# Loading a bias table in sixteen pieces and late expert weights in two, in a mixture-of-experts layer

### What does this kernel compute?

```python
x = layernorm(x + attention(x, w_qkv, w_out))            # (8, 512, 256)
probs = softmax(xf @ gate_w.T)                           # xf: 4096 tokens
_, idx = top_k(probs + gate_b, 6)
for W1, B1, W2, B2, W3, B3, c in experts:                # 16 experts, H = 176
    h = silu(xf @ W1.T + B1) * (xf @ W3.T + B3)
    y = y + c[:, None] * (h @ W2.T + B2)
z = silu(xf @ ws1.T + bs1) * (xf @ ws3.T + bs3) @ ws2.T + bs2
x = layernorm(x + y + z)
```

### Which lines change?

The bias table is loaded in 16 pieces of 176 KB, one in each block from 3 to 18, one expert's row a piece. Each late expert's weights are loaded in two pieces (columns 0 to 703, for the up projection, and 704 to 1215, for the down projection) in blocks 6m and 6m+1, each piece with a semaphore of its own, and each half of the split waits for its own piece. The blocks of the splits stay.

```diff
--- before.py
+++ after.py
@@ -176,11 +176,11 @@
 LATE_W = W_ITEMS - W_FRONT
 LATE_TURNS, END_TURNS = 2, 1
 LATE_W_AT = {6 * m + 4 + half: (m, half) for m in range(LATE_W) for half in range(2)}
-LATE_LOAD_AT = {6 * m: m for m in range(LATE_W)}
+LATE_LOAD_AT = {6 * m + half: (m, half) for m in range(LATE_W) for half in range(2)}
 LATE_CHECK = 4
 ON_PE = UNROLL * LATE_TURNS
-BIAS_LOADS = 4
-BIAS_LOAD_AT = {4 * n + 2: n for n in range(BIAS_LOADS)}
+BIAS_LOADS = 16
+BIAS_LOAD_AT = {n + 3: n for n in range(BIAS_LOADS)}
 END_LOADS = BLOCKS - LAST_BLOCKS - END_TURNS * UNROLL
 END_LOAD_AT = {END_LOADS + n: n for n in range(ST + 1)}
 END_SPLIT_AT = {END_LOADS + 7 + 2 * i: i for i in range(ST)}
@@ -487,7 +487,7 @@
         wt_hi = sem("wt_hi")
         wt_lo = sem("wt_lo")
         x1T_loaded = [sem(f"x1T_loaded{n}") for n in range(2)]
-        late_w_loaded = sem("late_w_loaded")
+        late_w_loaded = [sem(f"late_w_loaded{n}") for n in range(2)]
         late_w_hi = sem("late_w_hi")
         late_w_lo = sem("late_w_lo")
         x1T_hi_done = sem("x1T_hi_done")
@@ -1439,12 +1439,16 @@
                 nc.scalar.activation(y_sb[k % 4][:], y_ps[k % 2][:, 0:D], ACT.Copy,
                                      scale=combine[:, k:k + 1]).then_inc(y_out, 1)
 
-            def load_late_w(m):
+            def late_cols(half):
+                return slice(W2_AT * half, W_COLS if half else W2_AT)
+
+            def load_late_w(m, half):
                 if m == 0:
                     act.wait_ge(down_done, T1)
                 else:
                     act.wait_ge(late_w_lo, 2 * m)
-                act.dma_start(late_raw[:], we[W_ORDER[W_FRONT - ST + m]]).then_inc(late_w_loaded, 16)
+                cols = late_cols(half)
+                act.dma_start(late_raw[:, cols], we[W_ORDER[W_FRONT - ST + m], :, cols]).then_inc(late_w_loaded[half], 16)
 
             def load_biases(n):
                 rows = be.rearrange("(n e) u -> n (e u)", n=BIAS_LOADS)
@@ -1471,10 +1475,8 @@
                     if e == AFTER_SCATTER:
                         for n in range(2):
                             act.wait_ge(scattered[n], 16 * SCATTERS * (B // 2))
-                    act.wait_ge(late_w_loaded, 16 * (m + 1))
-                    copy(w_all[:, e, 0, 0:W2_AT], late_raw[:, 0:W2_AT]).then_inc(late_w_hi, 1)
-                else:
-                    copy(w_all[:, e, 0, W2_AT:W_COLS], late_raw[:, W2_AT:W_COLS]).then_inc(late_w_hi, 1)
+                act.wait_ge(late_w_loaded[half], 16 * (m + 1))
+                copy(w_all[:, e, 0, late_cols(half)], late_raw[:, late_cols(half)]).then_inc(late_w_hi, 1)
 
             def weigh_before(j0, adds, k, early):
                 turns = k // UNROLL
@@ -1503,7 +1505,7 @@
                             act.wait_ge(tab_loaded, 16 * BIAS_LOADS)
                         seed_biases(j0, k, experts[k])
                     if isinstance(j0, int) and j0 + k in LATE_LOAD_AT:
-                        load_late_w(LATE_LOAD_AT[j0 + k])
+                        load_late_w(*LATE_LOAD_AT[j0 + k])
                     if isinstance(j0, int) and j0 + k in BIAS_LOAD_AT:
                         load_biases(BIAS_LOAD_AT[j0 + k])
                     if isinstance(j0, int) and j0 + k in LATE_W_AT:
```

### What did one profiled run look like?

The page is one execution under the profiler, slowest core; times in us unless marked ns, Lnnn a source line. Parts: engine busy times, 40 slices in busy tenths (PEclk is TensorE's granted clock), DMA queues, the critical chain, the costliest instruction groups (busy, mean ns, idle before and its releaser), DMA issues.

```text
span 1073.7 us, 28012 instructions
## 1 busy us (share of the span) xinstructions
PE 990.1 (92%) x7534; PEld 790.3 (74%) x7535; DVE 811.7 (76%) x2622; ACT 734.6 (68%) x1859; POOL 752.8 (70%) x677
## 2 busy tenths in 40 slices
PE   8899999999999998889898999999999999999882
PEld 4545555556565554459888899999999999999871
DVE  8676878888888887848766777777777777777496
ACT  4477566676666666667445688888888888888545
POOL 4224448888888888877744677777777777777576
PEclk9899999999999999999999999999999999999986
DMA  6543244555555555467777987888887888788793
GB/s 185 164 120 105 80 144 148 185 160 174 169 167 167 167 164 188 130 199 242 249 233 210 211 133 131 133 132 132 132 132 131 134 133 134 134 134 175 194 380 130
DMA packets 134405, 176.28 MB, mean 164 GB/s; under 512 B 19328, under 2 KB 111536, under 8 KB 134064
## 3 DMA queue, kind: packets, MB, share of 16 engines
q1 hardware_dynamic: 88016, 105.83, 33.1%
q0 software_dynamic: 39024, 54.29, 28.9%
q10 hardware_dynamic: 7280, 15.11, 4.5%
HBM read 73.68 MB, written 78.17 MB: 141 GB/s over the span
## 4 chain that ended last, share of the span: by engine, by line
PE 69%; DVE 15%; ACT 5%; issue 5%; DMA 3%; POOL 1%; SPq 0%; ACTq 0%; POOLq 0%; DVEq 0%
PE psum L1116 17%; PE psum L838 11%; PE psum L1143 7%; PE psum L883 5%; PE psum L871 5%; PE psum L1146 4%; DVE rowmax L1623 4%; PE psum L852 4%; PE psum L1099 4%; PE psum L1129 2%; ACT probs L1239 2%; PE psum L1130 2%; PE psum L1080 2%; PE psum L858 2%; DMA z_d<-y_sb,tokens 2%
## 5 line engine op out<-in xcount | busy, mean ns | idle before, releaser
L1239 ACT ACTIVATE probs<-psum 128x512 f32<-128x512 f32 (+2 forms) x384 | 186.6, 531 | 118.4 <-PE psum L871 116.3
L1623 DVE TENSOR_REDUCE rowmax<-psum 128x1 f32<-128x512 f32 (+3 forms) x352 | 212.4, 633 | 54.3 <-PE psum L858 51.6
L2182 POOL DMA_INDIRECT xs_d<-x1p,index x192 | 205.7, 1071 | 51.9 <-issue 40.8
L1116 PE MATMUL psum<-we_hi_lo,xb_hi 128*128 x828 | 206.8, 332 | 0.0
L2254 POOL DMA_INDIRECT x_d<-y_sb,tokens x69 | 107.8, 1562 | 55.5 <-issue 31.3
L1970 DVE TENSOR_TENSOR hb<-psum,hb 128x176 f32<-128x176 f32 x207 | 70.6, 341 | 98.1 <-ACT hb L1420 95.8
L2094 POOL TENSOR_SCALAR_AFFINE_SELECT probs<-probs 128x512 f32<-128x512 f32 x128 | 87.3, 682 | 78.2 <-ACT probs L1239 75.9
L1116 PEld LDWEIGHTS psum<-we_hi_lo,xb_hi 128*128 128x128 f32 x828 | 137.4, 188 | 2.2 <-issue 0.2
L852 PE MATMUL psum<-stack_k,stack_q 96*128 96x256 bf16 (+3 forms) x512 | 128.5, 309 | 9.5 <-DVE rowmax L1623 3.1
L2254 POOL DMA_INDIRECT z_d<-y_sb,tokens x69 | 108.1, 1566 | 38.5 <-issue 26.4
L1116 PE MATMUL psum<-we_hi_lo,xb_lo 128*128 x414 | 133.9, 323 | 0.0
(11 more groups left out here) (227 smaller groups left out, 2592.2 us busy)
## 6 DMA issues: line engine op xcount, KB each, us to landing
xb<-xs_d SPq DMA_DIRECT2D x207, 138.0 KB
stack_q<-q_h SPq DMA_DIRECT2D x48, 128.0 KB
stack_k<-k_h SPq DMA_DIRECT2D x45, 128.0 KB
w_raw<-in_we SPq DMA_DIRECT2D x9, 608.0 KB, 4.4
xT_raw<-in_xT SPq DMA_DIRECT2D x9, 512.0 KB, 4.6
stack_q<-q_m SPq DMA_DIRECT2D x32, 128.0 KB
stack_k<-k_m SPq DMA_DIRECT2D x32, 128.0 KB
x_res<-in_x SPq DMA_DIRECT2D x8, 512.0 KB, 4.0
```

The lines of the kernel that those rows point to most:

```text
L1116: last = nc.tensor.matmul(uv, (xb_hi, xb_lo)[a][k % 2][:, d, :], w_flat[:, bass.ds(at + b * W_COLS + d * UP, UP)], start=False, stop=d == ...
L1239: nc.scalar.activation(probs[kt][:, heads[0]:heads[0] + n, :], st[f % ST_BANKS][:, 0:n * width].rearrange("p (h t) -> p h t", h=n), ACT.Ex ...
L1623: nc.vector.reduce_max(rowmax[gpar][:, heads[0]:heads[0] + n, qt], src, AX.X).then_inc(sm_free, 1)
L2182: nc.gpsimd.indirect_dma_start(out=xs_d[:, :], out_offset=bass.IndirectOffsetOnAxis(ap=index[tp][:, n:n + 1], axis=0), in_=x1p[tp][:, n // ...
```

### How long did it take before?

| | |
|---|---|
| time, median of 3 | 1072.71 us (1071.5 to 1073.32) |
| the profiled execution's own time | 1075.46 us |
| its span | 1073.7 us |
| busy: TensorE, VectorE, ScalarE, GpSimd | 990.1, 811.7, 734.6, 752.8 us |
| TensorE's granted clock, mean | 0.98 |
| bias table | 4 loads of 704 KB, issued 569.8 to 598.8 us, 4.3 to 8.8 us to landing |
| late weights | 4 loads of 608 KB, issued 566.1 to 610.3 us, 4.0 to 6.4 us to landing |
| bytes moved by DMA, 565 to 622 us | 11.55 MB |

### What was predicted before the run?

In the first 24 expert blocks TensorE sets the pace and loses time to transfers. Two thirds of its 4.2 us idle time was to come back: 1072.7 - 2.7 = 1070.0 us, range 1067.9 to 1072.6.

### What happened to the run time?

Run time stayed within half a per cent, down by 0.28%.

The kernel after took 1070.73 us (median of 19 runs) against 1073.94 us for the kernel before on the same chips (19 runs): ratio 0.9972, 95% interval 0.9961 to 0.9982, so 3.0 us faster, 1.9 to 4.2 us by the interval.

The account below looks back on a forecast made before the run.

Parts of the forecast that it names:

- Two gaps of 2.1 us, each under a long add into z_d, whose y_sb buffer ScalarE cannot refill: First 24 expert blocks: TensorE idles 2.1 + 2.1 us while adds into z_d take 8.70 and 7.41 us to land.
- 4.2 us can be had, and two thirds of it come back: First 24 blocks: of TensorE's 4.2 us idle, two thirds return, 2.7 us; all of it would give 1068.5 us.
- It is the largest demand of one block, 1312 KB against 530 KB, that has to fall: Weight and bias loads, first 24 blocks: one block's largest demand falls from 1312 to about 530 KB, so adds land sooner.
- Smaller packets would cost 2 to 4% of the stretch: Table loads: row pieces shrink from 5632 to 1408 bytes, costing some 2 to 4% more of the stretch's transfer time.
- 16 more issues on ScalarE, 5.4 us, mostly in idle time: ScalarE, first 24 blocks: 16 x 0.34 = 5.4 us of added issues, mostly inside its idle about 0.8 us a block.
- A steady demand could make most adds late, 1077 us: First 24 blocks: demand near the transfers' limit lands most adds later than 6.5 us, giving 1077 us; chance of slower 0.07.
- Nothing changes behind the written-out blocks: Blocks after the first 24, in the loop: the forecast's sum gave them no gain or loss.

### Why was the prediction right?

The prediction was 1070.0 us with a range of 1067.9 to 1072.6 us and a gain of 2.7 us; measured were 1070.73 us and a gain of 3.0 us (ratio 0.9972, interval 0.9961 to 0.9982). The main cause of the outcome is that the loads on ScalarE's queue, the bias table's above all, no longer hold back for so long the small transfers that the first 24 of the 207 blocks wait for: GpSimd's adds of result rows (from four y_sb buffers, into x1_d, z_d and y_d in turn; the profile writes x_d for x1_d), and the loads of block rows. TensorE stood for 4.55 us there before and for 1.16 us after, and these blocks took 55.69 us in place of 58.15 us. Two runs show that it is the loads. With all loads as before and ScalarE's later code moved exactly as far as the change moves it, the kernel took as long as before (ratio 1.0001) and TensorE still stood for 3.5 us. With 15/16 of the table's bytes left out, the same blocks took 52.37 us and TensorE stood for 0.12 us.

Point by point:

- *Two gaps of 2.1 us, each under a long add into z_d, whose y_sb buffer ScalarE cannot refill.* Right for the second gap, half right for the first. There ScalarE waited for the add into x_d, until 588.04 us, and TensorE itself for a load of block rows that landed at 588.46 us; the prediction had no wait for rows. Such waits of TensorE were 2.1 us in all in the kernel before, 2.1 and 1.1 us in two kernels with the old loads and moved code, and none in the kernel after. In the second gap the split of late weights, 0.78 us on ScalarE and 0.89 us on VectorE, came behind the add and before what TensorE waited for.
- *4.2 us can be had, and two thirds of it come back.* The first figure was too small: without the table's bytes the first 24 blocks are up to 5.8 us shorter, since waits short of a full stop cost too. The two thirds were not worked out from anything. Two thirds of 4.2 us and two fifths of 5.8 us happen to be nearly the same, so that the size came out is in part luck.
- *It is the largest demand of one block, 1312 KB against 530 KB, that has to fall.* This is the step that the runs do not bear out. With 16 pieces issued four at a time, in the blocks and amounts of the old loads, the first 24 blocks took 55.90 and 55.68 us in two kernels; with the pieces spread over blocks 3 to 18 and the weights whole, 55.69 and 55.04 us; with the old loads, 58.15, 57.23 and 57.93 us. So, in the traces, about 2.0 of 2.4 us come with the smaller pieces, and 0.4 us with the spreading. The timed runs agree that spreading adds little: side by side on one chip, with ScalarE's code equally long, the kernel took 1075.68 us in bursts and 1075.23 us spread. They are less sure that small pieces in bursts gain: ratio 0.9993 (0.9981 to 1.0004), where with the old loads and ScalarE's loop in the same place it was 1.0001 (0.9985 to 1.0017). Each trace is one execution, and two executions with the weights in pieces and the old table loads differed by 3.1 us in these blocks. And four issues in a row take 1.8 to 2.8 us of ScalarE, so the bursts in pieces are also drawn out by that much. That small pieces matter more than the spacing between blocks is therefore likely and not shown. Whole loads of weights were not to blame by themselves: with the table's bytes left out they stopped nothing.
- *Smaller packets would cost 2 to 4% of the stretch.* About right in size, and not seen in the time: the bulk queue's share went from 29.6 to 31.7%. The prediction counted them against the change, and the bursts in pieces speak for them as what helps. A packet of the table holds a DMA engine for 0.077 us in place of 0.28 us. The Trainium skill, DMA: Bandwidth & Descriptors, section "Queues, rings and completion order", says that a DMA engine takes its queues in turn and drains one packet of a queue before it goes on to the next, where a packet is typically 9 to 17 descriptors. The profile's packets of the table are single rows of one partition. If a packet in the page's sense holds as many such rows as before, an add's or a row's packet waits less behind small ones by that rule, which agrees with the two runs in bursts; that it is this turn-taking, and not something else about small pieces, no run here shows.
- *16 more issues on ScalarE, 5.4 us, mostly in idle time.* Too low: the 24 issues of the kernel after took 9.9 us, the 8 before 2.8 us, so 7.0 us more, since an issue close behind another took 0.45 us and more, and one 1.30 us. That most of it lies in idle time fits the gain, but no run separates it.
- *A steady demand could make most adds late, 1077 us.* This did not come: the profile gives the DMA engines as 1.10 and 1.12 busy at 585 to 589 and 605 to 609 us after the change, and TensorE worked for all of both stretches.
- *Nothing changes behind the written-out blocks* (the sum has no term for them). True for the kernel after (343.07 and 342.79 us for 167 blocks), by luck of its count of instructions. The prediction did not have this step among its risks. With the table in pieces alone the kernel was not faster (ratio 1.0016), because 12 more instructions on ScalarE made each of 14 turns of the loop 0.2 us longer, 2.7 us in all, which ate what the loads had given back. Twelve increments of an unused semaphore in the kernel before lengthened the turns as much (ratio 1.0026), and with four more instructions the table in pieces alone came to 0.9987.

How the gain divides between the two parts is only known roughly: with ScalarE's loop in places where it is not slowed, the table in pieces alone gave 0.9987 (0.9974 to 1.0001), the weights in pieces alone 0.9988 (0.9969 to 1.0006) and 0.9992 (0.9977 to 1.0008), both together 0.9972. That the weights in pieces help by themselves is likely and not shown: two kernels with the same loads took 54.74 and 57.80 us for the first 24 blocks.

### What carries over to other kernels?

Where small transfers on a tight path (here the adds, one into the same tensor every third block) share the DMA engines with bulk loads, try smaller pieces of the bulk first, before moving them about in time; the cost was 2 points of the DMA engines' time in that stretch here. Look at every small transfer that the pace-setting engine needs, and not only at those in the chain of waits: here loads of rows were as late as the adds. Any change of an engine's instruction count ahead of a hot loop can shift that loop's time by about as much as the change is worth (0.2 us a turn here, 2.7 us in all, against a gain of 3.0 us), so compare the loop's turn before and after, and where it differs though its code is the same, pad the code and time again before judging the change. An upper bound made by leaving work out has to be read in the stretch it is about, since leaving out one thing may remove another, as the reads of the expert numbers here.

### What did the runs show of the hardware?

- *The place of a loop's code.* Shifted by 0, 4 and 16 instructions, ScalarE's loop took 24.61 to 24.69 us a turn in seven kernels; shifted by 12, 24.86 to 24.90 us in three, whether the 12 were DMA issues or increments of a semaphore. Most of the added time is at the end of a turn: from the last copy of a bias to the next silu 1.49 to 1.51 us in the mean of 11 turns in the three, 1.27 to 1.31 us in the seven. The Trainium skill, Runtime: NRT & Kernel Launch, section "Instruction fetch mechanics", says that a taken branch to a page of code that is not resident has to fetch it by DMA first. That is not what is seen here: between 640 and 970 us, over 13 turns, the instruction queues of the kernel before moved a single packet, and two packets both in the slow kernel with 12 increments and in the fast one with 16. Why the place matters stays open.

```profile
q8 instruction: 1, 0.02, 0.0%
```

- *What reads of numbers cost a loop, at most.* Without ScalarE's reads of the expert numbers, a turn of 12 blocks took 24.08 us in place of 24.65 us, and TensorE was busy for 330.00 of 330.00 us between 640 and 970 us. The copy's source address was fixed at the same time and the loop's code was shorter and lay elsewhere, so these are not separated.
- *A stop may cost clock as well, or not.* Behind a stop of TensorE of 2.3 us the granted clock was 0.50 from 607 to 609 us in one kernel (the level of 1.2 GHz); behind the stops of 2.1 us in the kernel before, and behind one of 2.5 us in the kernel with 12 increments, it stayed at 1.00 (2.4 GHz).
- *An issue of a load can take longer behind another.* In the kernel after the issue of one table piece, directly behind one of weights, took 1.30 us in place of 0.33 us; four others in the same position took 0.45 to 0.56 us.

```profile
592.43 0.33 ACTq L1451 DMA_DIRECT2D late_raw<-in_we  x1
592.80 1.30 ACTq L1456 DMA_DIRECT2D bias_tab<-in_be  x1
```
